# A sparse graph layer with residual and layer norm: two more row tiles left wholly to the end, five closing groups instead of six, and 24 selection matrices built during the load

## The chip, the cores and the metric

The kernel runs on one core of a Trainium2 chip. The metric is the device time of one execution in microseconds (us), the median of several runs. Engines are named as in the profile: PE is TensorE, DVE is VectorE, ACT is ScalarE, POOL is GpSimd, SP is SyncE, which here only issues transfers.

## The reference

```python
A = adj + eye(4096)                  # adj: 4096 x 4096 of 0 and 1, 0.05% ones, float32
dinv = rsqrt(A.sum(axis=1))
A = A * dinv[:, None] * dinv[None, :]
h = concat([x[:2048] @ weightr, x[2048:] @ weightd])      # x: 4096 x 256
out = leaky_relu(A @ h + bias, 0.01)
return layernorm(x + out)            # over the 256 columns, eps 1e-5
```

## The kernel before

The 4096 rows are 32 tiles of 128 rows. Two phases follow each other.

**The load.** SP streams the adjacency matrix in, one row tile (2.1 MB) at a time in three column segments (1280, 1408 and 1408 wide), into three rotating buffers `raw`. The transfer of tile t+3 waits until tile t has been summed (`sum_ok`, ACT, L352, the degrees) and searched (`find_ok`, DVE, L661, which finds the columns of the ones, up to 8 per row and segment). After every four tiles DVE, PE and DVE turn the found columns into lists of table rows: `count_batch`, `starts_of`, `reach_of`, `steps_of`, `lanes_of`; the last one sets `lane_ok`. Meanwhile PE computes h, ACT scales it (L313) and stores it to three tables in memory (L319, the last tiles from SP), and POOL turns sums into degrees and roots.

**The gathers.** A (row tile, segment) is worked off in three steps: POOL issues an indirect transfer (L599) that gathers up to 128 table rows into a slot of `ring` (32 slots), DVE builds a 128 by 128 selection matrix (`build`, L708, comparing a constant with one column of `lane_row`), and PE multiplies the two (L503) on top of the tile's own rows (L489) and, on a tile's first visit, the bias times a diagonal matrix (L494; ACT makes the diagonal, `make_diag`, L327). Tiles 0 to 23 have their segments 0 and 1 worked off during the load in so-called early stages, whose sums ACT copies back to `acc` (L370). `FULL_FROM` = 24: tiles 24 to 31 have nothing done early, so all three segments are left to the end, though some of their gathers are issued ahead. The selection matrices of early stages (`S_EARLY` = 48) lie in `spread` and are built in the load. The other 48 are built after the load, into the freed buffers `raw`: 36 around `lanes_of(7)` and 12 (tiles 28 to 31) behind the fifth pair of the end.

**The end.** It works pair by pair (16 pairs of tiles, in the order of `END_GROUPS`). For a pair k: PE adds own rows and gathered rows, ACT copies the bank out (`sums_out`, L384; for the last pair each tile by itself, L391), DVE does the leaky ReLU, the addition of x, the statistics (`ending`: L762, L765, L767, L790; for the last pair L775, L778, L779). Behind the last pair of a group DVE forms the variances (L824, `var_ok`), ACT takes the roots (`deviations`, L402), DVE forms scale and shift (`shift`, five small instructions L800 to L804; it stands in the first pair of the next group, behind that pair's statistics) and ACT applies them (`normal`, L396, two instructions a pair). SP stores the pair (L289). x itself is scaled by the root of the degree (`scale_x`, L333): pairs 0 to 8 in the load (`X_EARLY` = 9), pairs 9 to 14 on ACT after its last early stage, pair 15 behind the second pair of the end. For the last pair DVE does one half (L833, `half_ok`, stored by L292) and ACT the other (stored by L294).

All engines run their instructions in program order, so what stands ahead of an instruction on its engine sets when it can start.

Of the kernel before, what the change touches and what calls it, by code (L numbers as in the profile page):

```python
# [5 lines left out]
C = 256  # L6
P = 128
TILES = N // P
# [25 lines left out]
U_AHEAD = 2  # L34
FULL_FROM = 24
X_EARLY = 9
END_GROUPS = ((0, 1, 2, 12), (3, 4, 5, 6), (7, 8, 9, 13), (10, 11), (14,), (15,))
AHEAD = 3
SIDE = ((28, 0), (28, 1))
S_FIRST = 36  # L40


def make_plan():
# [19 lines left out]
    lasts = {R: tuple(range(NS)) if R >= FULL_FROM else (NS - 1,) for R in ends}  # L63
    ahead = [(R, s) for R in range(FULL_FROM, FULL_FROM + BATCH) for s in range(NS - 1)]
    order[TILES - 3] = ahead[:AHEAD] + order[TILES - 3]
    order[TILES - 2] = ahead[AHEAD:-1]
    late = [ahead[-1], *SIDE] + [(R, s) for R in ends for s in lasts[R] if (R, s) not in ahead and (R, s) not in SIDE]
# [3 lines left out]
def sparse_path(nc, ctx, x, adj, wr, wd, bias, out, flag):  # L71
# [29 lines left out]
    last_stages = [N_EARLY + n for n, R in enumerate(ENDS) if R in LAST_ROWS]  # L101
    built = sorted((R, s) for R, segs in stage_segs[:N_EARLY] for s in segs)
    S_EARLY = len(built)
    built += [(stage_segs[k][0], s) for k in [*end_stages, *last_stages] for s in stage_segs[k][1]]
    built_at = {g: n for n, g in enumerate(built)}
# [74 lines left out]
    var_ok, sd_ok, shift_ok, y_ok = sem("var_ok"), sem("sd_ok"), sem("shift_ok"), sem("y_ok")  # L180
    stored = [sem(f"stored{k}") for k in range(Z_PAIRS)]
    half_ok, last_st = sem("half_ok"), sem("last_st")
    link, bad_ok, bad_ps, flag_ok = sem("link"), sem("bad_ok"), sem("bad_ps"), sem("flag_ok")
# [8 lines left out]
    def spread_of(n):  # L192

        if n < S_EARLY:
            return spread[:, n, :]
        b, first = ((TILES - 3) % RAW, n - S_EARLY) if n - S_EARLY < TILES else ((TILES - 2) % RAW, n - S_EARLY - TILES)
        return raw[:, b, first * P:(first + 1) * P]

# [33 lines left out]
    def rows_of(R, s):  # L232

        if (R, s) in SIDE:
            n = SIDE.index((R, s))
            first = (len(built) - S_EARLY - TILES) * P + n * C
# [13 lines left out]
    with nc.Block(no_gpsimd_drain=True) as block:  # L250

        @block.sync
        def _(sp):
# [38 lines left out]
            sp.dma_start(out_v[ENDS[-1] // 2][:, 0, :], z_pair(PAIRS - 1, 0, 1)).then_inc(last_st, 16)  # L292
            sp.wait_ge(y_ok, PAIRS)
            sp.dma_start(out_v[ENDS[-1] // 2][:, 1, :], z_pair(PAIRS - 1, 1, 1)).then_inc(last_st, 16)  # L294
# [6 lines left out]
        def _(act):  # L301
# [91 lines left out]
            def normal(k):  # L393
                act.wait_ge(shift_ok, group_of[k] + 1)
                for v in range(k // (PAIRS - 1), 2):
# [10 lines left out]
            for k in range(PAIRS):  # L406
# [12 lines left out]
                for _ in range(2):  # L419
                    if GROUPS_END[group_of[turned]][-1] <= k - U_AHEAD:  # L420
                        normal(turned)
                        turned += 1
            for k in range(turned, PAIRS):
                while rooted <= group_of[k]:
                    deviations(rooted)
                    rooted += 1
                normal(k)

        @block.tensor
        def _(pe):  # L430
# [66 lines left out]
            def gathered_rows(k):  # L497
                R, segs = stage_segs[k]
                pe.wait_ge(spread_ok, built_upto[k])
                for s in segs:  # L500
# [13 lines left out]
            for t in range(TILES + AFTER):  # L514
# [9 lines left out]
                if t % BATCH == 0 and 0 <= j < BATCHES:  # L524
                    steps_batch(j)
                for _ in visits_of(t - 2 if t < TILES - 1 else TILES - 3 if t == TILES + 1 else TILES):
                    add_rows(stage)
                    stage += 1
# [113 lines left out]
        def _(dve):  # L642
# [60 lines left out]
            def build(R):  # L703
                nonlocal n_built
                dve.wait_ge(lane_ok, R // BATCH + 1)
                while n_built < len(built) and built[n_built][0] == R:
                    cell = R * NS + built[n_built][1]
# [4 lines left out]
            for t in range(TILES + 1):  # L712
# [13 lines left out]
                if 1 <= t % BATCH <= 2 and j >= 0:  # L726
                    for R in range(j * BATCH + 2 * (t % BATCH) - 2, j * BATCH + 2 * (t % BATCH)):
                        if n_built < S_EARLY:
                            build(R)
                if t % BATCH == BATCH - 1:  # L730
                    dve.wait_ge(find_ok, t + 1)
                    count_batch(t // BATCH)

            assert n_built == S_EARLY
            dve.wait_ge(sum_ok, TILES - 1)

            for k in end_stages[:AFTER]:
                build(stage_segs[k][0])
            lanes_of(BATCHES - 1)
            for k in end_stages[AFTER:]:  # L740
                build(stage_segs[k][0])
            assert n_built == S_EARLY + S_FIRST

# [347 lines left out]
```

## Time and profile before

| | us |
|---|---|
| median of 3 runs (lowest to highest) | 285.54 (285.22 to 285.97) |
| the profiled execution's own time | 285.56 |
| its span, first to last instruction | 284.1 |
| busy in the span: DVE / ACT / PE / POOL | 242.9 / 200.9 / 166.3 / 119.2 |
| mean granted TensorE clock | 0.824 |

The time of an execution is a little longer than the span of its instructions. Busy times are averages over the two phases; which engine or transfer sets the pace has to be read separately for the load (to about 208 us), for the hand-over (to about 224 us) and for the end.

### The profile page before, as it was taken

How to read it: one execution, taken by the hardware profiler on the slowest of the kernel's cores; microseconds unless marked ns; L12 is line 12 of the kernel's file. 1: busy time of each engine (PE TensorE's matmuls, PEld its weight loads, DVE VectorE, ACT ScalarE, POOL GpSimd, SP SyncE). 2: the span in 40 equal slices, each digit the busy share in tenths (PEclk: the TensorE clock that was granted, in tenths of full speed). 3: DMA queues.
4: the chain of work that ended last, by engine and by line, in shares of the span. 5: the costliest groups of instructions: out<-in, count | busy, mean ns of one | idle time of the engine just before them, and what ended most of it. 6: DMA issues, size and time to landing. Idle time of an engine off the chain costs nothing.

```text
span 284.1 us, 2974 instructions
## 1 busy us (share of the span) xinstructions
PE 166.3 (59%) x684; PEld 126.8 (45%) x684; DVE 242.9 (85%) x538; ACT 200.9 (71%) x280; POOL 119.2 (42%) x166
## 2 busy tenths in 40 slices
PE   1426346065161999634940998767537897797800
PEld 1314234044141788523830886656425473474600
DVE  0698879999999997998899999798789499999970
ACT  2557777887888897989888677769874936244660
POOL 6001101011042850251062777577767777777300
PEclk9999675565757599875995799999968999999775
DMA  7999999999999999999999999999843434747541
GB/s 225 397 422 415 412 421 419 406 422 421 411 414 405 415 397 418 415 408 406 418 419 397 418 403 396 408 401 398 329 122 93 104 102 130 220 124 223 169 155 42
DMA packets 32346, 93.17 MB, mean 328 GB/s; under 512 B 4035, under 2 KB 16966, under 8 KB 32326
## 3 DMA queue, kind: packets, MB, share of 16 engines
q1 hardware_dynamic: 23542, 76.56, 67.5%
q0 software_dynamic: 4608, 12.59, 14.2%
q10 hardware_dynamic: 4176, 3.80, 3.9%
q8 instruction: 7, 0.11, 0.2%
q14 instruction: 13, 0.11, 0.1%
HBM read 84.54 MB, written 8.39 MB: 327 GB/s over the span
## 4 chain that ended last, share of the span: by engine, by line
DMA 33%; DVE 31%; ACT 14%; issue 11%; PE 5%; SPq 2%; ACTq 1%
DMA s_raw<-in_adj_dram 33%; DVE s_found L661 12%; ACT s_junk L352 7%; DVE s_raw L765 4%; DVE s_raw L762 4%; DVE s_stats L767 4%; PE s_bank L450 3%; ACT s_x_all L333 3%; SPq L268 2%; DVE s_stats L790 1%; ACTq L319 1%; DVE s_reach L682 1%; ACT s_acc L313 1%; ACT s_diag L327 1%; DVE s_raw L708 1%
## 5 line engine op out<-in xcount | busy, mean ns | idle before, releaser
L661 DVE FIND_INDEX8 s_found<-s_ones,s_raw 128x8 uint32<-128x1416 f32 (+1 forms) x96 | 150.8, 1581 | 0.0
L352 ACT ACTIVATE s_junk<-s_raw 128x4120 bf16<-128x4120 f32 x31 | 112.8, 3638 | 29.0 <-DMA s_raw<-in_adj_dram 28.8
L599 POOL DMA_INDIRECT s_ring<-rows,s_lane_idx x94 | 93.6, 996 | 29.8 <-issue 22.3
L450 PE MATMUL s_bank<-s_weights,s_x_cols 128*128 128x256 f32 x128 | 50.6, 564 | 67.6 <-ACT s_x_cols L306 47.1
L450 PEld LDWEIGHTS s_bank<-s_weights,s_x_cols 128*128 128x128 f32 x128 | 35.0, 286 | 77.6 <-issue 65.9
L607 POOL TENSOR_SCALAR s_deg<-s_sums 128x2 f32<-128x2 f32 x15 | 3.3, 220 | 111.3 <-ACT s_junk L352 111.2
L489 PE MATMUL s_bank<-s_acc,s_ident 128*128 128x256 f32 (+1 forms) x122 | 45.1, 453 | 4.2 <-ACT s_acc L370 4.2
L503 PE MATMUL s_bank<-s_ring,s_raw 128*128 128x256 f32 x92 | 25.7, 396 | 9.7 <-DMA s_ring<-rows,s_lane_idx 7.6
L503 PE MATMUL s_bank<-s_ring,s_spread 128*128 128x256 f32 x96 | 28.6, 387 | 0.0
L489 PEld LDWEIGHTS s_bank<-s_acc,s_ident 128*128 128x128 f32 x122 | 23.1, 197 | 7.7 <-ACT s_acc L370 4.7
L503 PEld LDWEIGHTS s_bank<-s_ring,s_raw 128*128 128x128 f32 x92 | 16.2, 192 | 22.6 <-issue 11.8
L396 ACT ACTIVATE s_raw<-s_raw,s_stats 128x256 f32<-128x256 f32 x31 | 16.2, 589 | 9.8 <-DVE s_stats L804 9.8
L494 PE MATMUL s_bank<-s_bias_rows,s_diag 128*128 128x256 f32 x64 | 20.3, 410 | 0.0
L503 PEld LDWEIGHTS s_bank<-s_ring,s_spread 128*128 128x128 f32 x96 | 19.0, 198 | 2.8
L370 ACT COPY s_acc<-s_bank 128x256 f32<-128x256 f32 x44 | 13.1, 390 | 6.7 <-PE s_bank L503 6.7
L438 PE MATMUL s_bank<-s_ident,s_x_all 128*128 128x128 f32 x64 | 13.7, 354 | 5.8 <-POOL s_lane_cells L576 5.8
L333 ACT ACTIVATE s_x_all<-s_x_all,s_root 128x256 f32<-128x256 f32 x32 | 13.9, 498 | 4.5 <-ACT s_acc L313 4.5
L661 DVE MATCH_VALUE_LOAD s_found<-s_ones,s_raw 128x8 f32 x96 | 7.5, 78 | 10.5 <-DMA s_raw<-in_adj_dram 10.3
L494 PEld LDWEIGHTS s_bank<-s_bias_rows,s_diag 128*128 128x128 f32 x64 | 13.3, 208 | 3.4 <-issue 1.4
L438 PEld LDWEIGHTS s_bank<-s_ident,s_x_all 128*128 128x128 f32 x64 | 10.8, 194 | 9.1 <-POOL s_lane_cells L576 5.8
L762 DVE SCALAR_TENSOR_TENSOR s_raw<-s_raw 128x512 f32<-128x512 f32 x15 | 10.6, 705 | 4.7 <-ACT s_raw L384 4.4
L327 ACT ACTIVATE s_diag<-s_ident,s_root 128x128 f32<-128x128 f32 x32 | 10.4, 396 | 4.9 <-ACT s_acc L313 3.7
(84 smaller groups left out, 176.0 us busy)
## 6 DMA issues: line engine op xcount, KB each, us to landing
s_raw<-in_adj_dram SPq DMA_DIRECT2D x64, 704.0 KB, 11.7
s_raw<-in_adj_dram SPq DMA_DIRECT2D x32, 640.0 KB, 9.2
s_x_all<-in_x_dram SPq DMA_DIRECT2D x8, 512.0 KB, 12.6
out_dram<-s_raw SPq DMA_DIRECT2D x15, 256.0 KB, 3.2
rows<-s_acc ACTq DMA_DIRECT2D x29, 128.0 KB, 7.2
s_ring<-rows,s_lane_idx POOLq DMA_INDIRECT x94, 5.7
rows<-s_acc SPq DMA_DIRECT2D x3, 128.0 KB, 2.4
s_weights<-in_L_gnn_weightr_dram SPq DMA_DIRECT2D x1, 256.0 KB, 8.4
```

Source lines behind the costliest of these rows:

```text
L327: nc.scalar.activation(diag[:, n % DIAGS, :], ident[:, :], ACT.Copy, scale=root[:, R:R + 1]).then_inc(diag_ok, 1)
L333: nc.scalar.activation(x_all[:, t, :], x_all[:, t, :], ACT.Copy, scale=root[:, t:t + 1]).then_inc(xs_ok, 1)
L352: nc.scalar.activation(junk[:, :], raw[:, t % RAW, :], ACT.Abs, accum_out=sums[:, t:t + 1]).then_inc(sum_ok, 1)
L396: i = nc.scalar.activation(z_pair(k, v, 1), z_pair(k, v, 1), ACT.Identity, bias=stat(k, 20 + v), scale=stat(k, 18 + v))
L438: i = nc.tensor.transpose(xT_bank[:, (v * KC + k) * P:(v * KC + k + 1) * P], x_all[:, 2 * m + v, k * P:(k + 1) * P], ident[:, :])
L450: i = nc.tensor.matmul(h_banks[m % 2][:, v * C:(v + 1) * C], x_cols[:, m % 2, v * KC + k, :], weights[:, side, k, :], start=(k == 0), stop ...
L489: nc.tensor.matmul(y, ident[:, :], acc[:, R:R + n, :].rearrange("p t n -> p (t n)"), start=True, stop=False, skip_group_check=True)
L494: nc.tensor.matmul(y_ps_of(m), diag[:, first_no[m] % DIAGS, :], bias_rows[:, :], start=False, stop=False, skip_group_check=True)
L503: i = nc.tensor.matmul(y_ps_of(k), spread_of(built_at[R, s]), rows, start=False, stop=s == segs[-1], skip_group_check=True)
L599: nc.gpsimd.indirect_dma_start(rows, None, tables[s], bass.IndirectOffsetOnAxis(ap=lane_idx[:, R * NS + s:R * NS + s + 1], axis=0)).then_i ...
L661: return nc.vector.max_index(found[:, t // BATCH % 2, t % BATCH, s, :], ones[:, 0:K], seg_cols(t, s, K))
L762: then(nc.vector.scalar_tensor_tensor(zk, zk, SLOPE, zk, ALU.mult, ALU.max))
```

## The change

- `FULL_FROM` goes from 24 to 22: tiles 22 and 23 no longer have an early stage. Their segments 0 and 1 are still gathered ahead, in front of those of tile 24, but multiplied in the end, with two diagonals more to make there.
- `END_GROUPS`: the order of pairs is new, with the wholly late pairs 11, 12 and 13 at places 3, 4 and 8 (before: 12 at place 3, 13 at place 11), and the last two pairs, 14 and 15, form one group instead of two. The final `shift` is then followed by `normal` for pair 14 on ACT and by both halves of pair 15 on DVE.
- Selection matrices: 20 more (segment 2 of tiles 0 to 19, "light") are built in the load, behind the searches of tiles 24 to 28, four each, in places of `spread` whose early use is over (a wait on `y_ps` guards each). 8 matrices of tiles 22 to 25 count as early as well; 4 of these were built early already. What remains, 24, is built around `lanes_of(7)`; the 12 behind the fifth pair go.
- PE waits for `light_ok` too in each stage of the end.
- No line of `scale_x` changes; the early stages that stood before it on ACT do.

```diff
-FULL_FROM = 24
+FULL_FROM = 22
 X_EARLY = 9
-END_GROUPS = ((0, 1, 2, 12), (3, 4, 5, 6), (7, 8, 9, 13), (10, 11), (14,), (15,))
+END_GROUPS = ((0, 1, 2, 11), (12, 3, 4, 5), (13, 6, 7, 8), (9, 10), (14, 15))
-S_FIRST = 36
+S_MORE = 8
+S_LIGHT = 20
+LIGHT_FROM = 24
...
-    ahead = [(R, s) for R in range(FULL_FROM, FULL_FROM + BATCH) for s in range(NS - 1)]
-    order[TILES - 3] = ahead[:AHEAD] + order[TILES - 3]
-    order[TILES - 2] = ahead[AHEAD:-1]
+    ahead = [(R, s) for R in range(FULL_FROM, TILES - BATCH) for s in range(NS - 1)]
+    order[TILES - 3], order[TILES - 2] = ahead[:AHEAD + CAP], ahead[AHEAD + CAP:-1]
...
-    built = sorted((R, s) for R, segs in stage_segs[:N_EARLY] for s in segs)
+    more = [(FULL_FROM + n // 2, n % 2) for n in range(S_MORE)]
+    built = sorted([(R, s) for R, segs in stage_segs[:N_EARLY] for s in segs] + more)
     S_EARLY = len(built)
+    light = [(R, NS - 1) for R in range(S_LIGHT)]
+    built += light
...
+        if n < S_EARLY + S_LIGHT:
+            return spread[:, built_at[n - S_EARLY, 0], :]
...
             sp.wait_ge(half_ok, 1)
             sp.dma_start(out_v[ENDS[-1] // 2][:, 0, :], z_pair(PAIRS - 1, 0, 1)).then_inc(last_st, 16)
-            sp.wait_ge(y_ok, PAIRS)
+            sp.wait_ge(half_ok, 2)
             sp.dma_start(out_v[ENDS[-1] // 2][:, 1, :], z_pair(PAIRS - 1, 1, 1)).then_inc(last_st, 16)
...
-            for k in range(turned, PAIRS):
+            for k in range(turned, PAIRS - 1):
...
+                if k >= N_EARLY:
+                    pe.wait_ge(light_ok, S_LIGHT)
+                top = built_upto[k]
+                pe.wait_ge(spread_ok, top if top <= S_EARLY else max(S_EARLY, top - S_LIGHT))
...
-                for _ in visits_of(t - 2 if t < TILES - 1 else TILES - 3 if t == TILES + 1 else TILES):
+                for _ in visits_of(t - 2):
...
+                if 0 <= t - LIGHT_FROM < S_LIGHT // BATCH:
+                    for R in range((t - LIGHT_FROM) * BATCH, (t - LIGHT_FROM + 1) * BATCH):
+                        cell = R * NS + NS - 1
+                        dve.wait_ge(y_ps, stage_of[R, 0] + 1)
+                        nc.vector.tensor_scalar(spread_of(S_EARLY + R), lanes32[:, :], lane_row[:, cell:cell + 1], None,
+                                                ALU.is_equal).then_inc(light_ok, 1)
...
-            for k in end_stages[AFTER:]:
+            for k in [*end_stages[AFTER:], *last_stages]:
                 build(stage_segs[k][0])
...
-                if k == 4:
-                    for n in last_stages:
-                        build(stage_segs[n][0])
...
-            nc.vector.tensor_scalar(z_pair(k, 0, 1), z_pair(k, 0, 1), stat(k, 18), stat(k, 20),
-                                    ALU.mult, ALU.add).then_inc(half_ok, 1)
+            for v in range(2):
+                nc.vector.tensor_scalar(z_pair(k, v, 1), z_pair(k, v, 1), stat(k, 18 + v), stat(k, 20 + v),
+                                        ALU.mult, ALU.add).then_inc(half_ok, 1)
```

## Rows read from the trace of the kernel before

**Rows 1.** The page: the chain that ended last, by engine

```profile
DMA 33%; DVE 31%; ACT 14%; issue 11%; PE 5%; SPq 2%; ACTq 1%
```

**Rows 2.** A stretch of the load: us, busy by engine, granted clock, DMA share, GB/s

```profile
180.00:203.00 23.00, 16.78 (x86) 13.59 (x84) 18.33 (x31) 17.63 (x27) 16.61 (x20) 1.00 1.02 402
```

**Rows 3.** DVE, 180 to 208.5 us by line, and four builds by time

```profile
L661 DVE MATCH_VALUE_LOAD s_found<-s_ones,s_raw 128x8 f32 x12 | 1.1, 88 | 5.9 <-DMA s_raw<-in_adj_dram 5.9
...
174.07 0.90 DVE L708 TENSOR_SCALAR s_spread<-s_lanes,s_lane_row 128x128 f32<-128x128 f32 x4
```

**Rows 4.** ACT by time at the hand-over: start, us, what, [idle before]

```profile
216.97 0.65 ACT L370 COPY s_acc<-s_bank 128x256 f32<-128x256 f32 x2 [5.74 <-PE s_bank L503]
...
218.69 4.88 ACT L333 ACTIVATE s_x_all<-s_x_all,s_root 128x256 f32<-128x256 f32 x12
223.47 1.05 ACT L384 COPY s_raw<-s_bank 128x512 f32<-128x512 f32 x2
```

**Rows 5.** POOL by time: the first and the last of 38 gathers

```profile
215.96 0.95 POOL L599 DMA_INDIRECT s_ring<-rows,s_lane_idx  x1 [0.30 <-issue]
...
264.80 1.16 POOL L599 DMA_INDIRECT s_ring<-rows,s_lane_idx  x1 [0.30 <-issue]
```

**Rows 6.** PE by time, hand-over and end

```profile
210.96 0.87 PE L470 MATMUL s_bank<-s_steps,s_reach 128*128 128x11 f16 x12 [0.84 <-DVE s_steps L688]
...
219.01 0.67 PE L503 MATMUL s_bank<-s_ring,s_raw 128*128 128x256 f32 x2 [1.21 <-DVE s_raw L708]
...
227.94 2.75 PE L503 MATMUL s_bank<-s_ring,s_raw 128*128 128x256 f32 x12
...
269.59 0.70 PE L503 MATMUL s_bank<-s_ring,s_raw 128*128 128x256 f32 x2 [1.39 <-DMA s_ring<-rows,s_lane_idx]
```

**Rows 7.** DVE by time in the end

```profile
224.07 0.69 DVE L762 SCALAR_TENSOR_TENSOR s_raw<-s_raw 128x512 f32<-128x512 f32 x1 [4.37 <-ACT s_raw L384]
...
234.52 0.68 DVE L762 SCALAR_TENSOR_TENSOR s_raw<-s_raw 128x512 f32<-128x512 f32 x1
...
237.95 2.44 DVE L708 TENSOR_SCALAR s_raw<-s_lanes,s_lane_row 128x128 f32<-128x128 f32 x12
...
271.78 0.41 DVE L775 SCALAR_TENSOR_TENSOR s_raw<-s_raw 128x256 f32<-128x256 f32 x1
...
272.68 0.43 DVE L779 BATCH_NORM_STATS2 s_stats<-s_raw 128x6 f32<-128x256 f32 x1
...
274.28 0.16 DVE L824 SCALAR_TENSOR_TENSOR s_stats<-s_deg,s_stats 128x2 f32<-128x2 f32 x1
```

**Rows 8.** ACT by time, the last 7 us of work

```profile
270.33 0.37 ACT L391 COPY s_raw<-s_bank 128x256 f32<-128x256 f32 x1 [0.74 <-PE s_bank L503]
...
274.13 1.09 ACT L396 ACTIVATE s_raw<-s_raw,s_stats 128x256 f32<-128x256 f32 x2 [1.32 <-DVE s_stats L804]
275.12 0.19 ACT L402 ACTIVATE s_stats<-s_stats 128x2 f32<-128x2 f32 x1
276.33 0.60 ACT L396 ACTIVATE s_raw<-s_raw,s_stats 128x256 f32<-128x256 f32 x1 [1.02 <-DVE s_stats L804]
```

**Rows 9.** SP's last stores: landing of L289 (275.2 us), of L294

```profile
277.16 0.43 SPq L294 DMA_DIRECT2D out_dram<-s_raw  x1
...
DMA to landing us min/median/max: 2.1/2.1/2.1
...
DMA to landing us min/median/max: 1.8/1.8/1.8
```

**Rows 10.** Stretches as in rows 2; the first two show PE alone

```profile
92.00:93.00 1.00, 0.28 (x1) 0.50 1.01 408
...
98.00:99.00 1.00, 1.00 (x4) 0.60 1.03 409
...
212.00:214.00 2.00, 2.00 (x6) 1.55 (x6) 1.90 (x11) 0.00 (x0) 0.65 (x1) 0.50 0.52 153
214.00:216.00 2.00, 2.00 (x9) 1.69 (x8) 2.00 (x12) 0.00 (x0) 1.39 (x3) 0.79 0.23 66
```

More of the change, by code:

```diff
@@ L63, in make_plan @@
     lasts = {R: tuple(range(NS)) if R >= FULL_FROM else (NS - 1,) for R in ends}
-    ahead = [(R, s) for R in range(FULL_FROM, FULL_FROM + BATCH) for s in range(NS - 1)]
-    order[TILES - 3] = ahead[:AHEAD] + order[TILES - 3]
-    order[TILES - 2] = ahead[AHEAD:-1]
+    ahead = [(R, s) for R in range(FULL_FROM, TILES - BATCH) for s in range(NS - 1)]
+    assert not order[TILES - 3]
+    order[TILES - 3], order[TILES - 2] = ahead[:AHEAD + CAP], ahead[AHEAD + CAP:-1]
     late = [ahead[-1], *SIDE] + [(R, s) for R in ends for s in lasts[R] if (R, s) not in ahead and (R, s) not in SIDE]
@@ L101, in sparse_path @@
     last_stages = [N_EARLY + n for n, R in enumerate(ENDS) if R in LAST_ROWS]
-    built = sorted((R, s) for R, segs in stage_segs[:N_EARLY] for s in segs)
+    more = [(FULL_FROM + n // 2, n % 2) for n in range(S_MORE)]
+    built = sorted([(R, s) for R, segs in stage_segs[:N_EARLY] for s in segs] + more)
     S_EARLY = len(built)
-    built += [(stage_segs[k][0], s) for k in [*end_stages, *last_stages] for s in stage_segs[k][1]]
+    light = [(R, NS - 1) for R in range(S_LIGHT)]
+    built += light
+    built += [(stage_segs[k][0], s) for k in [*end_stages, *last_stages] for s in stage_segs[k][1]
+              if (stage_segs[k][0], s) not in more + light]
     built_at = {g: n for n, g in enumerate(built)}
@@ L181, in sparse_path @@
     stored = [sem(f"stored{k}") for k in range(Z_PAIRS)]
+    light_ok = sem("light_ok")
     half_ok, last_st = sem("half_ok"), sem("last_st")
@@ L195, in spread_of @@
             return spread[:, n, :]
-        b, first = ((TILES - 3) % RAW, n - S_EARLY) if n - S_EARLY < TILES else ((TILES - 2) % RAW, n - S_EARLY - TILES)
-        return raw[:, b, first * P:(first + 1) * P]
+        if n < S_EARLY + S_LIGHT:
+            return spread[:, built_at[n - S_EARLY, 0], :]
+        n -= S_EARLY + S_LIGHT
+        return raw[:, (TILES - 3) % RAW, n * P:(n + 1) * P]
     def y_pair(k):
@@ L235, in rows_of @@
             n = SIDE.index((R, s))
-            first = (len(built) - S_EARLY - TILES) * P + n * C
+            first = n * C
             return raw[:, (TILES - 2) % RAW, first:first + C], side_ld[n], 16
@@ L394, in normal @@
                 act.wait_ge(shift_ok, group_of[k] + 1)
-                for v in range(k // (PAIRS - 1), 2):
+                for v in range(2):
                     i = nc.scalar.activation(z_pair(k, v, 1), z_pair(k, v, 1),
@@ L498, in gathered_rows @@
                 R, segs = stage_segs[k]
-                pe.wait_ge(spread_ok, built_upto[k])
+                if k >= N_EARLY:
+                    pe.wait_ge(light_ok, S_LIGHT)
+                top = built_upto[k]
+                pe.wait_ge(spread_ok, top if top <= S_EARLY else max(S_EARLY, top - S_LIGHT))
                 for s in segs:
@@ L705, in build @@
                 dve.wait_ge(lane_ok, R // BATCH + 1)
-                while n_built < len(built) and built[n_built][0] == R:
+                while n_built < len(built) and built[n_built][0] == R and built[n_built] not in light:
                     cell = R * NS + built[n_built][1]
@@ L734, in _ @@
             assert n_built == S_EARLY
+            n_built += S_LIGHT
             dve.wait_ge(sum_ok, TILES - 1)
@@ L739, in _ @@
             lanes_of(BATCHES - 1)
-            for k in end_stages[AFTER:]:
+            for k in [*end_stages[AFTER:], *last_stages]:
                 build(stage_segs[k][0])
-            assert n_built == S_EARLY + S_FIRST
             def check_lists():
@@ L832, in _ @@
             k = PAIRS - 1
-            nc.vector.tensor_scalar(z_pair(k, 0, 1), z_pair(k, 0, 1), stat(k, 18), stat(k, 20),
-                                    ALU.mult, ALU.add).then_inc(half_ok, 1)
+            for v in range(2):
+                nc.vector.tensor_scalar(z_pair(k, v, 1), z_pair(k, v, 1), stat(k, 18 + v), stat(k, 20 + v),
+                                        ALU.mult, ALU.add).then_inc(half_ok, 1)
             dve.wait_ge(bad_ps, 1)
```

## The prediction

> **What bounds the kernel now.** I read the chain of work that ended last first: a third of it is transfer of the adjacency matrix and nearly a third DVE [rows 1], so there are two phases. In the load, the stretches show the 16 DMA engines full (share 1.02, 402 GB/s) from 180 to 203 us [rows 2]: memory sets the pace. DVE is nearly as busy, but in its last four tiles it waited 5.9 us in all for segments to land [rows 3]. That is the spare time into which builds could go.
>
> At the hand-over the timeline of ACT shows two early copies (tiles 22 and 23) behind a wait of 5.74 us for PE, then 12 scalings of x in 4.88 us, and only then, at 223.47, the first copy of the end [rows 4]. DVE had waited 4.37 us for it and began at 224.07 [rows 7]. The gathers of that pair were ready earlier: PE multiplied the first at 219.01, on landing [rows 6].
>
> In the end DVE goes on without a gap worth naming until its last statistics stop at 272.68 + 0.43 = 273.1 [rows 7]. Beside it POOL issues gathers without pause: from 215.96 to 264.80 are 37 steps of 1.32 us [rows 5]. The last one lands at 269.59, PE needs 0.70 for it [rows 6] and ACT's copy ends at 270.70 [rows 8]; DVE takes it up at 271.78 [rows 7]. So POOL's queue stands only 1.1 us behind DVE: work taken from DVE in the end can bring 1.1 us there and no more. Behind the last statistics come a shift, two applications by ACT, a root, a second shift at whose end (276.33) the last applications start [rows 8], and the last store at 277.16, landed 1.8 later, at 278.96 [rows 9].
>
> **The change, step by step.**
>
> *Builds in the load.* Four builds took 0.90, that is 0.21 to 0.22 each [rows 3]. 20 light ones and 4 of tiles 24 and 25 are added by tile 29: 24 x 0.2125 = 5.1 us. They put DVE's searches of tiles 25 to 28 0.85 to 3.4 us later, which the waits of 5.9 us take up before the last segment, with 0.8 over. SP issues a tile's transfer when the tile three before is searched and summed. For tiles 28 to 30 that is about 1 us later, but two tiles are still queued in front at a share of 1.02 [rows 2], so the data land when they did. Cost: 0. If the cover were missing, each us would delay the last lists, POOL's queue and the end one to one; bounds 0 and 5.1, and I take 0, because spare and cost are both read in the same rows. The added waits on `y_ps` are for stages of four or more tiles ago. POOL's first three gathers of tile 29's turn are now of tiles 22 and 23, whose lists are old, so the lists of tiles 24 to 27, about 2.4 us later, hold up nothing.
>
> *Hand-over.* ACT no longer waits for PE's tiles 22 and 23. With two more diagonals at about 0.3 each it goes straight on from 211.6: 6 diagonals 2.0, 12 scalings 4.9 [rows 4], ready at 218.5. `scale_x` is thus sooner by what stood before it, though no line of it moves. The first pair is then set by the gathers: the first at 219.01 [rows 6], the second one step of POOL later at 220.3, multiplied by 221.2, copied by 221.7. DVE starts at about 221.7 instead of 224.07. `lanes_of(7)` and hence POOL start as before, since DVE was waiting there for PE.
>
> *Pairs 3 and 4.* Two wholly late pairs now follow each other. Twelve matmul instructions took 2.75, in steps of 0.22, hence 2.6 [rows 6]; own rows and bias of two tiles add 0.86 each (four times a 256-column step). Pair 3 is done at 227.94 + 2.6 = 230.53, as before; pair 4 needs 4.3 more: 234.85, copied by 235.4. DVE, which would have been ready at 234.0, waits; before, it began pair 4 at 234.52 [rows 7]. So of the 2.4 us gained at the hand-over nothing is left, and 0.9 is lost, at pair 4.
>
> *From pair 4 on.* Before, 271.78 - 234.52 = 37.26 us passed from the start of pair 4 to the last half [rows 7]. The 12 builds in it go (2.44 with overlap, 2.35 of time [rows 7]); shifts (4), checks and variances stay. 235.43 + 37.26 - 2.35 - 0.07 (one variance less) = 270.3. The last copy comes at 270.70 [rows 8], so now the gathers set the start: 270.75. Gain here 1.03.
>
> *The closing group.* Statistics of the last half take 273.12 - 271.78 = 1.34: 272.1. One shift less stands before the last variance: before, it was done at 274.44 [rows 7], 1.32 after the statistics with a shift of 0.99; now 0.33 after, 272.4. The root waited for ACT's applications until 275.12 [rows 8]; now ACT has those of pair 13 until 270.70 + 2.0 = 272.7, root to 272.9. The shift ends 1.02 after the root as before [rows 8]: 273.9 against 276.33, gain 2.4. But behind it ACT applies two halves for pair 14 (1.09 [rows 8]) where it did one, and SP has three stores left, not two: 275.0, 275.4, last one 275.8, against 277.16 [rows 9]. Gain 1.35. A store of 256 KB took 2.1 to land, one of 128 KB 1.8, so 128 KB more cost 0.3 [rows 9]; 384 KB now stand in front of the last store, 0.9, but were issued up to 0.8 ahead. Bounds 0 and 0.9; I take 0.25, nearer to 0, because of that lead. Landed at 277.85 against 278.96: gain 1.1. What follows is unchanged.
>
> *PE's clock.* Tiles 22 and 23 kept PE at work from 210.96 [rows 6]; its clock was at half (0.50) in 212 to 214 and full from about 214.85 (0.79 of the mean over 214 to 216) [rows 10], 3.9 us after work began. Now PE has two instructions of own rows there and then nothing until 219, so it goes into the end at half speed, 1.2 GHz. From 220.3 to the end of pair 4 it has 12.5 us of work at full clock; at half until time c, it is done at 220.3 + 12.5 + (c - 220.3) / 2, which is 234.85 for c = 224.4. A rise as before, 3.9 after 219.0 or 220.3, costs nothing. The slowest I saw came at 98.8, 6.1 us after work began at 92.7 [rows 10]: c = 226.4 costs 1.0. Bounds 0 and 1.0; I take 0.1, nearest to the rise of 214.85. The Trainium skill says the same in "TensorE: Matmul & The Clock Gate", Part 1: an idle array runs at 1.2 GHz and gets 2.4 GHz only after it has kept busy. By that rule taking out PE work in front of the end is not free; here the trace agrees (0.50 from 212 on, after PE's idle time).
>
> **Sum.** Against the profiled execution's own 285.56 (span 284.1; the median of the runs, 285.54, is the same): 285.56 - 1.1 + 0.1 = 284.5.
>
> **The rivals.**
> A, the forecast, 284.1 to 284.9: chance 0.48.
> B, PE's clock rises only 6 us after its restart, or the last gather lands up to a microsecond later among stores placed otherwise. Each goes one to one into the last start of DVE. For it: the last pairs' gathers landed 4.8 after issue, the first 3.05 [rows 5, 6], so landing is not fixed. Against it: PE at half speed is busy without a gap, which is what preceded each rise. 284.8 to 285.5; 0.30.
> C, slower: the load's spare does not hold. Place: DVE between tiles 24 and 31, price one to one. It decides at 1.1 + 0.8 = 1.9 us of added DVE time beyond 5.1, that is 0.29 a build instead of 0.21; slower by 0.3% from 2.8. At twice the cost of a build, 10.2 - 5.9 = 4.3 are uncovered: 285.56 - 1.1 + 4.3 = 288.8. Against it: a build beside gathers takes no longer than one in the end (2.44 for 12 [rows 7]). Chance 0.12.
> D, more gain: the last gather lands sooner (DVE could take it at 270.5, 0.25 more), no queueing at the last store (0.25 more): 283.9 to 284.1; 0.10. Beyond that DVE is the limit again.
> That the change does not do what it says could only be ACT still waiting at the hand-over; even so pair 4 is set by PE at 234.85 as long as the first copy is out by 223.5, so it would cost nothing. It is no case of its own.
>
> **The numbers.** 0.3% of 285.5 is 0.86 us, about what a measurement can tell from no change; the line is at 284.68. Three quarters of A (0.36) and D (0.10) lie below it: faster 0.46. The rest of A (0.12) and B (0.30): same 0.42. C: slower 0.12. The range 283.9 to 285.6 holds A, D and B and leaves out C.
>
> **What would show it.** Right: DVE's waits for segments in tiles 28 to 31 fall from 5.9 to about 0.8, its last search still starts at 206.7; ACT idle before 219 and the first DVE instruction of the end at 221.5 to 222; a wait of DVE of 1 to 1.5 before pair 4, then none; PE's clock 0.5 from 219 to about 224; 24 builds behind the load; last gather issued at 264.8; last shift over at 273.9, last store issued at 275.8. Wrong: a last search later than 207, POOL starting the end's gathers later than 213.4, or DVE's start of pair 4 after 236.5.

## The result

The changed kernel takes 283.86 us (median of 6 runs, 282.98 to 284.25) against 285.64 (285.06 to 285.97) for the kernel before, measured together: ratio 0.994, 95% interval 0.9921 to 0.9959. It is 1.78 us faster by the medians, where the sum had said 1.1. The median lies at the lower end of the range (283.9), at the price of rival D (283.9 to 284.1) rather than of the forecast A. The profiled execution took 284.20, which is in A, 1.36 less than the profiled one of before. The same kernel measured once more beside other ones (below) gave 283.95 against 285.60, ratio 0.9929 (0.9907 to 0.9952).

The page of the changed kernel, span and chain by engine, answers to [rows 1]:

```profile
span 282.7 us, 2963 instructions
...
DMA 31%; DVE 22%; ACT 13%; issue 11%; PE 9%; POOL 8%; SPq 2%; ACTq 2%; POOLq 0%
```

POOL is now in the chain that ended last, with 8%, and DVE's share fell by 9 points: in this execution the chain of the end runs through POOL's gathers too. In the second trace of the same kernel, further down, DVE has 33% and POOL 2%. So these shares alone don't tell which of the two sets the end; the rows by time do.

DVE from 180 to 208.4 us by line, the answer to [rows 3]:

```profile
L673 DVE MATCH_VALUE_LOAD s_found<-s_ones,s_raw 128x8 f32 x13 | 1.0, 78 | 1.0 <-DMA s_raw<-in_adj_dram 1.0
```

The waits for segments fell from 5.9 to 1.0: 4.9 of the 5.1 us of builds went there. (Twelve of the 24 builds stand before 180 us; from 150 to 180 DVE had no such wait in either trace.)

DVE by time (the answer to [rows 7]): last search, first pair, pairs 3 and 4, the last half, the root's return.

```profile
205.88 0.09 DVE L673 MATCH_VALUE_LOAD s_found<-s_ones,s_raw 128x8 f32 x1 [0.73 <-DMA s_raw<-in_adj_dram]
...
222.00 0.69 DVE L780 SCALAR_TENSOR_TENSOR s_raw<-s_raw 128x512 f32<-128x512 f32 x1 [4.79 <-ACT s_raw L393]
...
231.30 0.69 DVE L780 SCALAR_TENSOR_TENSOR s_raw<-s_raw 128x512 f32<-128x512 f32 x1 [1.50 <-ACT s_raw L393]
...
235.54 0.69 DVE L780 SCALAR_TENSOR_TENSOR s_raw<-s_raw 128x512 f32<-128x512 f32 x1 [1.48 <-ACT s_raw L393]
...
270.75 0.42 DVE L793 SCALAR_TENSOR_TENSOR s_raw<-s_raw 128x256 f32<-128x256 f32 x1
...
272.85 0.18 DVE L818 RECIPROCAL s_stats<-s_stats 128x4 f32<-128x4 f32 x1 [0.27 <-ACT s_stats L411]
```

The end starts 2.1 us sooner, and by pair 4 all of it is gone: 235.54 against 234.52 before. The last half starts at 270.75 against 271.78.

ACT by time, [rows 4] and [rows 8]: h scaled for the last time, scalings of x, first copy, root, last applications. Then POOL, [rows 5]: a small instruction of `degrees`, the first gather behind the lists, the last gather.

```profile
211.46 0.84 ACT L322 ACTIVATE s_acc<-s_bank,s_dinv 128x256 f32<-128x256 f32 x2 [1.93 <-POOL s_dinv L630]
...
214.52 4.88 ACT L342 ACTIVATE s_x_all<-s_x_all,s_root 128x256 f32<-128x256 f32 x12
221.38 0.58 ACT L393 COPY s_raw<-s_bank 128x512 f32<-128x512 f32 x1 [1.99 <-PE s_bank L515]
...
272.60 0.21 ACT L411 ACTIVATE s_stats<-s_stats 128x4 f32<-128x4 f32 x1
273.85 1.09 ACT L405 ACTIVATE s_raw<-s_raw,s_stats 128x256 f32<-128x256 f32 x2 [1.04 <-DVE s_stats L822]
```

```profile
208.98 0.97 POOL L622 TENSOR_SCALAR s_deg<-s_sums 128x1 f32<-128x1 f32 x1
...
213.10 0.98 POOL L611 DMA_INDIRECT s_raw<-rows,s_lane_idx  x1 [0.30 <-issue]
...
265.11 0.95 POOL L611 DMA_INDIRECT s_ring<-rows,s_lane_idx  x1 [0.30 <-issue]
```

PE's first and last gathered products, [rows 6], and its clock (the number before the DMA share) in two stretches, [rows 10]:

```profile
218.62 1.19 PE L515 MATMUL s_bank<-s_ring,s_spread 128*128 128x256 f32 x2 [5.64 <-DMA s_ring<-rows,s_lane_idx]
...
269.08 1.22 PE L515 MATMUL s_bank<-s_ring,s_raw 128*128 128x256 f32 x2 [0.53 <-DMA s_ring<-rows,s_lane_idx]
```

```profile
221.00:223.00 2.00, 2.00 (x4) 0.88 (x3) 0.97 (x2) 0.58 (x1) 1.70 (x2) 0.50 0.44 125
223.00:225.00 2.00, 2.00 (x8) 1.31 (x7) 1.63 (x6) 0.90 (x3) 1.45 (x2) 0.93 0.24 72
...
268.00:270.00 2.00, 1.47 (x4) 0.50 (x2) 1.76 (x10) 0.44 (x2) 0.00 (x0) 0.50 0.80 278
```

The last store and its landing, [rows 9]:

```profile
275.90 0.45 SPq L303 DMA_DIRECT2D out_dram<-s_raw  x1
...
DMA to landing us min/median/max: 1.8/1.8/1.8
```

It lands at 277.7 against 278.96.

### The profile page after: what moved, and what is told of

The parts are those of the page before. It is cut to its first block, busy times and chain, and to the rows that moved or that the text cites. A ratio compares the mean times of both kernels' runs of the same rounds, so it can differ in the third digit from the quotient of the medians.

```text
span 282.7 us, 2963 instructions
## 1 busy us (share of the span) xinstructions
PE 165.9 (59%) x680; PEld 126.0 (45%) x680; DVE 241.7 (86%) x534; ACT 200.0 (71%) x276; POOL 120.3 (43%) x166
## 4 chain that ended last, share of the span: by engine, by line
DMA 31%; DVE 22%; ACT 13%; issue 11%; PE 9%; POOL 8%; SPq 2%; ACTq 2%; POOLq 0%
DMA s_raw<-in_adj_dram 26%; DVE s_found L673 16%; ACT s_junk L361 7%; POOL s_ring L611 6%; DMA s_ring<-rows,s_lane_idx 5%; PE s_bank L515 4%; PE s_bank L459 3%; PE s_bank L498 2%; SPq L277 1%; ACT s_junk L353 1%; ACT s_acc L322 1%; DVE s_spread L720 1%; DVE s_spread L746 1%; ACTq L328 1%; DVE s_reach L694 1%
## 5 line engine op out<-in xcount | busy, mean ns | idle before, releaser
L515 PE MATMUL s_bank<-s_ring,s_spread 128*128 128x256 f32 x144 | 42.8, 393 | 6.7 <-DMA s_ring<-rows,s_lane_idx 6.5
L515 PEld LDWEIGHTS s_bank<-s_ring,s_spread 128*128 128x128 f32 x144 | 27.4, 196 | 18.0 <-issue 15.0
L405 ACT ACTIVATE s_raw<-s_raw,s_stats 128x256 f32<-128x256 f32 x30 | 15.6, 590 | 7.3 <-DVE s_stats L822 7.3
L503 PE MATMUL s_bank<-s_bias_rows,s_diag 128*128 128x256 f32 x64 | 18.7, 383 | 0.0
L393 ACT COPY s_raw<-s_bank 128x512 f32<-128x512 f32 x15 | 8.5, 573 | 11.9 <-PE s_bank L515 11.9
L515 PE MATMUL s_bank<-s_ring,s_raw 128*128 128x256 f32 x44 | 13.5, 417 | 4.5 <-DMA s_ring<-rows,s_lane_idx 4.5
L322 ACT ACTIVATE s_acc<-s_bank,s_dinv 128x256 f32<-128x256 f32 x32 | 13.2, 464 | 1.9 <-POOL s_dinv L630 1.9
L503 PEld LDWEIGHTS s_bank<-s_bias_rows,s_diag 128*128 128x128 f32 x64 | 12.7, 199 | 3.6 <-issue 1.9
L379 ACT COPY s_acc<-s_bank 128x256 f32<-128x256 f32 x42 | 12.5, 391 | 1.0 <-PE s_bank L515 0.9
```

Of the source, the lines that this page charges most:

```text
L322: nc.scalar.activation(acc[:, t, :], h_banks[m % 2][:, v * C:(v + 1) * C], ACT.Copy, scale=dinv[:, t:t + 1]).then_inc(g_ok, 1)
L379: nc.scalar.copy(acc[:, R, :], y_ps_of(stage)).then_inc(acc_ok, 1)
L405: i = nc.scalar.activation(z_pair(k, v, 1), z_pair(k, v, 1), ACT.Identity, bias=stat(k, 20 + v), scale=stat(k, 18 + v))
L503: nc.tensor.matmul(y_ps_of(m), diag[:, first_no[m] % DIAGS, :], bias_rows[:, :], start=False, stop=False, skip_group_check=True)
L515: i = nc.tensor.matmul(y_ps_of(k), spread_of(built_at[R, s]), rows, start=False, stop=s == segs[-1], skip_group_check=True)
```

## The experiments

Times are medians; each kernel was measured in five or more rounds beside the kernel before, whose median in the three groups of runs was 285.43 (the first four), 285.26 (the next four) and 285.60 (the last four). The ratio to it is what compares across groups; the changed kernel's is 0.994 and 0.9929.

### The 12 builds behind the fifth pair, back again

```diff
-            for k in [*end_stages[AFTER:], *last_stages]:
+            for k in end_stages[AFTER:]:
                 build(stage_segs[k][0])
...
                 ending(k)
+                if k == 4:
+                    for n in last_stages:
+                        build(stage_segs[n][0])
```

> The changed kernel with one part undone: the 12 selection matrices of tiles 28 to 31 are built behind the fifth pair again. My theory, that DVE and POOL's gathers now end level (the last half started 0.05 us after its copy), says the whole 2.35 us of DVE time comes back less about 0.25 of slack: 2.1 us slower than the changed kernel's 283.86, at about 285.9, which is level with or above the kernel before. Rival, that the gathers alone set the end: no change, 283.9. Rival, that PE or ACT paces the pairs: under 1 us.

286.35 us, ratio 1.003 (1.0011 to 1.005): 2.5 us slower than the changed kernel, and slower than the kernel before. DVE by time:

```profile
235.43 0.69 DVE L780 SCALAR_TENSOR_TENSOR s_raw<-s_raw 128x512 f32<-128x512 f32 x1 [1.38 <-ACT s_raw L393]
...
238.88 2.44 DVE L720 TENSOR_SCALAR s_raw<-s_lanes,s_lane_row 128x128 f32<-128x128 f32 x12
...
272.75 0.41 DVE L793 SCALAR_TENSOR_TENSOR s_raw<-s_raw 128x256 f32<-128x256 f32 x1
```

The last half starts at 272.75 instead of 270.75, though the last gather was issued at 264.58 and multiplied at 267.51. DVE has no slack left. Against the kernel before, its pair 4 starts 0.91 later (235.43 against 234.52) and its last half 0.97 later (272.75 against 271.78): DVE pays what pair 4 lost as soon as the builds are back.

### The 20 light builds behind the load instead of in it

```diff
-                if 0 <= t - LIGHT_FROM < S_LIGHT // BATCH:
...
+            for R in range(4):
+                light_build(R)
             lanes_of(BATCHES - 1)
+            for R in range(4, S_LIGHT):
+                light_build(R)
```

> The changed kernel with the 20 light matrices built after the load, 4 ahead of the last lists and 16 behind them, ahead of the other 24. My theory: DVE stands idle from 217.2 to 222.0 at the hand-over, 16 x 0.2 = 3.2 us fit in there and the 4 ahead of the lists fit in its wait of 1.14 us for PE; so 283.9 as the changed kernel, within 0.3 us, and the spent places in the load bring nothing by themselves. Rival, that every build taken from behind the load is time won: 4.1 us slower, 288.

283.89 us, ratio 0.9946 (0.9929 to 0.9963): no difference from the changed kernel. DVE by time at the hand-over:

```profile
213.01 3.22 DVE L755 TENSOR_SCALAR s_spread<-s_lanes,s_lane_row 128x128 f32<-128x128 f32 x16
216.15 5.00 DVE L720 TENSOR_SCALAR s_raw<-s_lanes,s_lane_row 128x128 f32<-128x128 f32 x24
222.32 0.69 DVE L784 SCALAR_TENSOR_TENSOR s_raw<-s_raw 128x512 f32<-128x512 f32 x1 [1.18 <-ACT s_raw L393]
```

All 40 builds are done 1.2 us before the first pair's data come. The reuse of spent places in the load moved work from one gap to another.

### The last two pairs in groups of their own

```diff
-END_GROUPS = ((0, 1, 2, 11), (12, 3, 4, 5), (13, 6, 7, 8), (9, 10), (14, 15))
+END_GROUPS = ((0, 1, 2, 11), (12, 3, 4, 5), (13, 6, 7, 8), (9, 10), (14,), (15,))
...
-            sp.wait_ge(half_ok, 2)
+            sp.wait_ge(y_ok, PAIRS)
```

> The changed kernel with the last two pairs in groups of their own, as before the change, with the last half applied by ACT again. My theory: the last shift ends about 1.4 us later (275.3 instead of 273.9), but one application less and one store less stand behind it, so the last store is issued only 0.3 us later and lands 0.1 to 0.3 later: 284.0 to 284.2. Rival, that the shift and the wait saved are the gain: 1.4 us slower, 285.3.

284.30 us, ratio 0.9956 (0.9941 to 0.9971): 0.4 above the changed kernel's median, which the intervals do not tell from no difference. Its last shift ended at 275.06 instead of 273.85, and its last store was issued at 275.89 instead of 275.90. But its last half had started 0.24 sooner (270.51). From the last half to the last store it took 5.38 us, as the kernel before did, and the changed kernel 5.15: in these traces the one group is worth 0.23. The rest of the shift saved is paid back with ACT's second application and SP's third store.

### Tiles 22 and 23 half done in the load again

```diff
-FULL_FROM = 22
+FULL_FROM = 24
-END_GROUPS = ((0, 1, 2, 11), (12, 3, 4, 5), (13, 6, 7, 8), (9, 10), (14, 15))
+END_GROUPS = ((0, 1, 2, 12), (3, 4, 5, 6), (7, 8, 9, 13), (10, 11), (14, 15))
-S_MORE = 8
+S_MORE = 4
```

> The changed kernel with tiles 22 and 23 half done early again (and the order of pairs of before, with 14 and 15 in one group). My theory: ACT's wait at the hand-over comes back, DVE starts the end 2 us later, at about 224, but without two wholly late pairs in a row it waits no more before pair 4, and the gathers set the last start as they do now: 283.9, within 0.3. Rival, that scaling x sooner is what gains: 2 us slower, 285.9.

283.41 us, ratio 0.9941 (0.9914 to 0.9968): as the changed kernel, though two of the twelve executions took 286.0 and 286.1, which stays unexplained. DVE by time, the first pair and the last half:

```profile
223.76 0.69 DVE L780 SCALAR_TENSOR_TENSOR s_raw<-s_raw 128x512 f32<-128x512 f32 x1 [6.41 <-ACT s_raw L393]
...
270.19 0.42 DVE L793 SCALAR_TENSOR_TENSOR s_raw<-s_raw 128x256 f32<-128x256 f32 x1 [0.91 <-ACT s_raw L400]
```

The end starts 1.8 us later than in the changed kernel, and yet DVE waits 0.91 for the last copy. Leaving tiles 22 and 23 to the end in the new order, and x scaled sooner with it, is worth nothing.

### The wholly late pairs apart

```diff
-END_GROUPS = ((0, 1, 2, 11), (12, 3, 4, 5), (13, 6, 7, 8), (9, 10), (14, 15))
+END_GROUPS = ((0, 1, 2, 11), (3, 4, 12, 5), (6, 7, 13, 8), (9, 10), (14, 15))
```

> The changed kernel with pair 12 two places later (order 11, 3, 4, 12, 5) and pair 13 too (6, 7, 13, 8), so that no two wholly late pairs are neighbours. My theory: DVE's wait of 1.48 us before pair 4 goes and it runs ahead, but the last gather still lands at 269, so the wait turns up before the last half: 283.9, within 0.3. Rival, that DVE alone sets the end: 1.3 us faster, 282.6.

283.46 us, ratio 0.9944 (0.9922 to 0.9965): no difference. The wait before pair 4 went and came back before the last half:

```profile
270.00 0.43 DVE L793 SCALAR_TENSOR_TENSOR s_raw<-s_raw 128x256 f32<-128x256 f32 x1 [0.51 <-ACT s_raw L400]
```

PE's last product started at 268.33 and took 1.22 at a clock of 0.50 (268 to 270 us), where the kernel before needed 0.70. That is 0.52, as much as this wait. So the gathers and PE's clock hold up the last half here together, and this kernel does not tell them apart.

### The halves of the last pair stored first

```diff
-            for k in range(PAIRS - 1):
+            for k in range(PAIRS - 2):
                 store(k)
...
+            for v in range(2):
+                sp.wait_ge(half_ok, v + 1)
+                sp.dma_start(out_v[ENDS[-1] // 2][:, v, :], z_pair(PAIRS - 1, v, 1)).then_inc(last_st, 16)
+            store(PAIRS - 2)
```

> The changed kernel with SP storing the two halves of the last pair as DVE finishes them, ahead of pair 14, whose store waits for ACT. My theory: the last store is then pair 14's, issued when ACT is done (275.0 instead of 275.9); it lands 2.1 to 2.4 later instead of 1.8: 0.4 to 0.6 us faster, 283.3 to 283.5. Rival, that the three stores' data queue in any order: no change, 283.9.

283.84 us, ratio 0.9945 (0.992 to 0.9969): no gain in the time, as the rival had it. In the trace the last store was issued 1.31 behind the last shift (273.64, then 274.95) instead of 2.05, and landed 2.2 later; the span ended 8.5 behind the shift instead of 8.9. A gain of 0.4 us is smaller than what the intervals can show, so this kernel alone decides neither for my theory nor for the rival; see the two changes together below.

### PE kept at work at the hand-over

```diff
             own_rows(N_EARLY, 2)
+            for _ in range(4):
+                nc.tensor.matmul(xT_bank[:, :], ident[:, :], acc[:, 0:2, :].rearrange("p t n -> p (t n)"),
+                                 start=True, stop=True)
```

> The changed kernel with four unused matrix products added on PE at the hand-over, in its wait of 5.6 us for the first gather, so that it may come into the end at full clock. My theory: the low clock until 223.1 delays only the first two pairs, pair 4 is done at 234.9 either way, so 283.9, within 0.3; DVE starts up to 0.7 earlier. Rival, that the clock costs time through pair 4: 0.5 to 1 us faster, 283.0 to 283.4.

284.87 us, ratio 0.9975 (0.9956 to 0.9994): about 1 us slower than the changed kernel, which neither side expected. Up to the end it went as the first theory had it: full clock from 219 us, DVE's first pair at 221.30 (0.7 sooner), last shift over at 273.11. The unaltered kernel, profiled again, had the same 273.11 without the products, so the clock at the hand-over gained nothing. DVE's pair 4 and last half, and PE's last product:

```profile
235.01 0.69 DVE L783 SCALAR_TENSOR_TENSOR s_raw<-s_raw 128x512 f32<-128x512 f32 x1 [1.48 <-ACT s_raw L393]
...
270.02 0.41 DVE L796 SCALAR_TENSOR_TENSOR s_raw<-s_raw 128x256 f32<-128x256 f32 x1
```

```profile
268.29 1.22 PE L515 MATMUL s_bank<-s_ring,s_raw 128*128 128x256 f32 x2 [0.17 <-DMA s_ring<-rows,s_lane_idx]
```

What differs is behind the last store (275.16): the span ends 8.24 later, against 6.8 in the changed kernel's trace. The transfers from 276 us on, changed kernel, then this one:

```profile
q8 instruction: 2, 0.03, 1.7%
```

```profile
q8 instruction: 3, 0.05, 3.1%
```

One more transfer of instructions stands there. The unaltered kernel's second trace shows the same (3 transfers, 8.24 us), so it is not the products alone. The other twelve traces have one or two and a stretch of 6.45 to 7.15; that the third transfer is the cause is not shown. Ten of this kernel's twelve executions took 284.6 to 285.3 us and two 283.3 and 283.4, as if most had the longer stretch; why was not tried.

### More DVE time in the load

```diff
                         dve.wait_ge(y_ps, stage_of[R, 0] + 1)
+                        nc.vector.tensor_reduce(twice[:, R:R + 1], lanes32[:, :], AX.X, ALU.max)
                         nc.vector.tensor_scalar(spread_of(S_EARLY + R), lanes32[:, :], lane_row[:, cell:cell + 1], None,
```

> The changed kernel with 20 more instructions of about 0.19 us on DVE in the load, a reduction of 128 columns beside each light matrix (unused results): 3.8 us more of DVE time, where its remaining waits for segments are 1.0 us. My theory: what the spare does not cover, 2.8 us, delays the last search, the lists and all gathers one to one: 2.5 to 3 us slower, 286.5 to 286.9. Rival, that late searches are made up for while the lists and tables are awaited, or that transfers issued later cost more: under 1 us, or over 4 us.

287.61 us, ratio 1.0094 (1.0066 to 1.0121): 4.1 us slower than the changed kernel would be beside it (0.994 x 285.26 = 283.55); its profiled execution took 287.19, 3.0 more than the changed kernel's. The median is above what I had expected (286.5 to 286.9), the profiled execution 0.3 above. DVE, 180 to 209 us:

```profile
L674 DVE MATCH_VALUE_LOAD s_found<-s_ones,s_raw 128x8 f32 x14 | 1.0, 74 | 0.0
```

No wait for a segment is left, and the last search starts at 209.73 instead of 205.96. Of these 3.8 us, 0.8 were there before the first added instruction: four builds that start at 150.34 in the changed kernel's trace start at 151.13 here. The other 3.0 are the 3.8 of added work less about the 1.0 of waits. The last shift ends 2.98 later (276.83). So the spare was real and is used up: this is rival C with its cover gone, at about one to one in the trace. Why the medians are 4.1 apart is not shown; the profiled execution is the fastest of the six.

### The changed kernel once more

> The changed kernel itself, unaltered, as a yardstick for the three kernels beside it: 283.9, ratio 0.994 to the kernel before.

283.95 us, ratio 0.9929 (0.9907 to 0.9952), from 282.70 to 284.99. Its trace differs from the first in three ways. One is PE's clock at the end: clock and last product of this execution,

```profile
268.00:270.00 2.00, 0.70 (x2) 0.30 (x2) 1.82 (x8) 0.82 (x3) 0.00 (x0) 1.00 0.59 207
```

```profile
268.44 0.70 PE L515 MATMUL s_bank<-s_ring,s_raw 128*128 128x256 f32 x2 [0.85 <-DMA s_ring<-rows,s_lane_idx]
```

against 0.50 and 1.22 in the first. The second is DVE's start of pair 4, and with it the last half:

```profile
234.99 0.69 DVE L780 SCALAR_TENSOR_TENSOR s_raw<-s_raw 128x512 f32<-128x512 f32 x1 [1.49 <-ACT s_raw L393]
...
270.03 0.41 DVE L793 SCALAR_TENSOR_TENSOR s_raw<-s_raw 128x256 f32<-128x256 f32 x1
```

The last shift ended at 273.11 instead of 273.85, and most of that is not the clock. From pair 4 to the last half DVE took 35.04 us here, without a wait, and 35.01 in the kernel with PE kept at work at the hand-over. In the first trace pair 4 started 0.55 later (235.54). PE had waited there for a gather that it multiplied at 225.59, and went on without a gap from then on; here it had no wait behind 220 us. DVE alone would thus have reached the last half at about 270.57 in the first trace, and it started at 270.75. So at most 0.2 of the 0.74 is due to the slower product. The kernel with PE kept at work at the hand-over confirms it: clock at half, last product 1.22, and the same last shift as here with full clock. The third difference is the stretch behind the last store, 8.24 against 6.8. The chain by engine of this page, against DVE 22% and POOL 8% in the first:

```profile
DVE 33%; DMA 27%; ACT 13%; issue 10%; PE 8%; POOL 2%; SPq 2%; ACTq 2%; POOLq 0%
```

### Pairs apart and halves first, together

The diffs of both kernels above.

> Two changes together: wholly late pairs apart (11, 3, 4, 12, 5 and 6, 7, 13, 8) and the halves of the last pair stored ahead of pair 14. By the traces of the two alone, the last shift ends at 273.1 and the last store is issued 1.3 us behind it instead of 2.05: a span of 281.4 and 282.9 to 283.1 us, 0.7 to 1 us faster than the changed kernel. Rival, that both gains are chance differences between executions: 283.9.

282.76 us, ratio 0.9907 (0.988 to 0.9934), the fastest kernel of the study: 1.2 us below the changed kernel beside it (ratios 0.9907 and 0.9929; their intervals overlap, so that it beats the kernel before is shown, and that it beats the changed one is likely only). The trace has what was expected: span 281.4, last shift over at 273.13, last store issued 1.31 behind it. DVE waited 1.05 for the last copy, with PE's clock at 0.50 from 268 us.

### Four gathers left out

In the order with the wholly late pairs apart, stores as in the changed kernel. LEFT_OUT holds the third segment's gather (s = 2) of tiles 6, 7, 8 and 9; their products stay, on what the buffers hold.

```diff
             def gather(R, s):
+                if (R, s) in LEFT_OUT:
+                    return
```

> The order of pairs apart as above, and four gathers of the end left out (segment 2 of tiles 6 to 9; PE multiplies whatever rows lie in their ring slots, so that part of the result is not computed). POOL's queue becomes 4 x 1.3 = 5.2 us shorter. My theory, that DVE stands right behind the gathers: only DVE's wait of 0.51 us before the last half goes, 0.5 us faster than with the order alone (283.5), so 283.0. Rival, that the gathers alone set the end: 3 us or more faster, under 281.

282.97 us, ratio 0.9917 (0.9892 to 0.9941): 1.0 below the unaltered kernel beside it and 0.8 in the trace against the order alone (last shift over at 272.30 instead of 273.11). The last gather was issued 5.1 us sooner (259.51), and DVE by time had no wait before the last half:

```profile
269.21 0.41 DVE L797 SCALAR_TENSOR_TENSOR s_raw<-s_raw 128x256 f32<-128x256 f32 x1
```

So 5 us of gathers are worth under 1 us: DVE stands that close behind POOL. The rival, that the gathers alone set the end, is out; it would have given under 281.

### PE kept at work before the last gathers

Added to the kernel with pairs apart and halves first.

```diff
                 for s in segs:
                     rows, landed, value = rows_of(R, s)
+                    if R == TILES - 1:
+                        nc.tensor.matmul(xT_bank[:, :], ident[:, :], acc[:, 0:2, :].rearrange("p t n -> p (t n)"),
+                                         start=True, stop=True)
                     pe.wait_ge(landed, value)
```

> As the kernel with pairs apart and halves first, and one unused 512-column product ahead of each of the last three waits of PE for a gather, to keep it at work. The trace of the changed kernel shows the granted clock at 0.50 from 268 us and its last product in 1.22 us instead of 0.70. If the clock stays up, the last shift ends 0.5 us sooner, at 272.6, and the time is 282.4 to 282.6, unless the added PE instructions lengthen the stretch behind the last store as in the kernel with four products at the hand-over (8.2 us instead of 6.8), then 283.8. Rival, that the clock does not rise or the unused products delay the last ones: the last shift not before 273.1.

283.80 us, ratio 0.9937 (0.9919 to 0.9955): 1.0 slower than the same kernel without the products. PE by time:

```profile
268.17 0.70 PE L521 MATMUL s_bank<-s_ring,s_raw 128*128 128x256 f32 x2 [0.58 <-DMA s_ring<-rows,s_lane_idx]
268.70 1.02 PE L518 MATMUL s_bank<-s_acc,s_ident 128*128 128x512 f32 x2
269.56 0.59 PE L521 MATMUL s_bank<-s_ring,s_raw 128*128 128x256 f32 x2
```

The clock stayed at 1.00 and the last product took 0.59. Its gather had landed 3.7 us after its issue at 264.83, at about 268.5, so it could have started at 268.70; the unused product in front kept it until 269.56. That costs 0.86, against the 0.6 that the clock gives back (1.22 less 0.59). The last shift ended at 273.70, 0.57 later than in the same kernel without the products. A part of this is a gather: the last but one was multiplied at 268.17 instead of 267.50, though issued only 0.14 later. The rival, a last shift not before 273.1, came true; its price is not separated from that landing.

## Why the prediction held, and where it was off

*Builds in the load at no cost: right for DVE, wrong on when the data land.* Waits of DVE 5.9 to 1.0, forecast 0.8; 3.8 us more of DVE work there cost 3.0 to 4.1. "So the data land when they did" missed in both directions. One tile was summed later, because its last segment landed later. ACT's sum, before and after:

```profile
177.62 3.64 ACT L352 ACTIVATE s_junk<-s_raw 128x4120 bf16<-128x4120 f32 x1
```

```profile
178.43 3.64 ACT L361 ACTIVATE s_junk<-s_raw 128x4120 bf16<-128x4120 f32 x1 [0.64 <-DMA s_raw<-in_adj_dram]
```

The last search began sooner, at 205.96 and not 206.7. The two traces without light builds in the load (before, and the kernel with them behind the load) have 206.68 and 206.72; all with them have 206.15 or less, the one with more DVE time in the load apart. So with transfers issued a little later the last segment landed up to 0.7 sooner; the cause was not tried.

*Lists of tiles 24 to 27 hold up nothing: right, but POOL was late anyway.* It needs ACT's sums, and the late sum put its next instruction at 182.25 instead of 181.44; with gathers back to back it was still 0.78 late at 208.98 instead of 208.20. There a small instruction of `degrees`, 0.23 us before, took 0.97, beside a 0.95 us DVE instruction of `reach_of` with two operands in SBUF. The Trainium skill states in "SBUF — State Buffer", section "SBUF: two separate sides", that such a DVE instruction and a GpSimd one that reads SBUF exclude each other: the one that starts first keeps the other out for its whole length. The trace agrees for a POOL instruction that comes second, 0.97 against 0.95. The other order does not show it: in the kernel before, `reach_of` began at 209.66, within a POOL instruction recorded from 209.29 for 0.72, and took 0.95 all the same (spans on POOL are rough). In the second trace of the changed kernel the first instruction began before `reach_of`, at 208.97, and took its 0.23; the next one, at 209.26, took 0.85 instead of 0.19. One of the two meets `reach_of` either way; with the light builds behind the load, POOL is there at 208.22 and neither does. ACT then waited 1.93 for POOL (1.81 in the second trace), and of the 0.7 us won in the load only 0.25 reached the first gather behind the lists (213.10 against 213.35).

*Hand-over and pair 4: right.* DVE's start was 222.0 for 221.7, pair 4 at 235.54 for 235.43, the wait before it 1.48 for 1.4. The kernel with tiles 22 and 23 early again shows that the 2 us won at the hand-over are worth 0 behind two wholly late pairs in a row.

*12 builds off DVE: right. Gathers then set the last start: right to 0.2 us, and by luck.* DVE's own way from pair 4 to the last half took 35.04 us, not the 34.84 of the sum, and so ends at about 270.57 in the first trace. The gathers would have been ready sooner: the last one landed at 269.08, not 269.59, which at full clock gives 270.23 (270.75 less 0.52). DVE, not the gathers, would have set the start. That it was 270.75, as worked out, came of a product that took 0.52 longer at half clock. In the second trace DVE did set it, at 270.03, with ACT's copy over by 269.55. What holds is that the two stand level: builds back cost 2.5 us, gathers away bring 0.8 to 1.0.

*Closing group: right up to the last shift, mis-sized behind it.* The last shift ended at 273.85 for 273.9 and the last store was issued at 275.90 for 275.8. The term of 0.25 for its queueing was not there: it landed after 1.8. From the last half to the last store the sum had 0.32 of gain (1.35 less 1.03) and the traces show 0.23 (5.38 to 5.15).

*PE's clock: right at the start, missed at the end.* It rose at about 223.3 (0.93 is the mean over 223 to 225), before the 224.4 up to which it costs nothing. But in the profiled execution it had fallen to half again by 268 us, after PE's waits of 0.74 and 1.35 for the last gathers, and the last product took 1.22 instead of 0.70. I had not asked what a PE less busy in the end does to its last products. The start of the last half lost at most 0.2 by it, since DVE was not ready sooner, and nothing in the kernel with PE kept at work at the hand-over. With the wholly late pairs apart, where DVE does wait, it costs up to 0.5.

*The size.* 1.1 was forecast, less 0.1 for the clock; the profiled execution gained 1.36, the medians 1.78 and 1.65. In the profiled execution the last store landed 1.26 sooner (277.7 against 278.96): 1.1, the 0.25 of queueing that was not there, less 0.1 for its later issue; another 0.1 lies behind the landing. The forecast was thus right in direction and about right in size, but the median lies at the very edge of its range. Why the medians are 0.3 to 0.4 further apart than the two profiled executions is not shown; 1.36 lies inside the interval of the result. Three things differ between the two traces of the changed kernel: a gather's landing at the hand-over (0.55 us at pair 4 and at the end), the clock at the last products (up to 0.2) and the stretch behind the last store (6.8 or 8.24 us). How often each occurs was not measured.

## What to carry to other kernels

Before moving work off a busy engine, look how far behind it the next one stands: here it was 1.1 us, and the last half could start only 1.03 sooner, though 2.3 us of builds went. Of the parts taken back one at a time, only these 12 builds in the engine's closed run changed the time clearly. Work moved from one idle gap to another, and an earlier start ahead of a later wait, gain nothing even where each does what it was meant to. A number that comes out as worked out can still come of two errors that cancel; a second trace of the same kernel shows it. When two queues have become level, the next microsecond needs both shortened, or the serial steps behind their last result, such as the order of the last stores; here the latter is likely rather than shown.

## What the runs showed that I had not expected

- A POOL instruction of 0.23 us took 0.97 beside a DVE instruction of 0.95 that reads two operands from SBUF, or its neighbour of 0.19 took 0.85; a delay of 0.8 us on POOL was enough to make them meet.
- PE's clock at the last products was half (0.50) in one execution and full in another of the same kernel; the same two instructions took 1.22 or 0.70.
- The stretch behind the last store was 6.8 us with two late transfers of instructions and 8.24 with three, in two executions of one kernel.
- With transfers issued later in the load, the last segment landed up to 0.7 us sooner, and a tile in the middle was summed 0.8 later (178.43 against 177.62).
